# Row sums folded and moved, z blocks reordered at a pass boundary: a two-pass graph layer on one core

## The edit

For row blocks 9 to 15 VectorE folds the sums of four row groups into one before TensorE adds them over the partitions, and the sums of blocks 10 to 15 stand one to four known tiles before the end of their block. ScalarE and VectorE no longer wait for the end of the first pass before the second. The second pass takes blocks 0 to 9 and then 14, 13, 12, 11, 10, and the lags of the z steps are shorter. The norms of late blocks are stored by DMA straight to SBUF, those of the first five go through DRAM early. Row tile 0 of the similarities starts with column pairs 0 to 3, 6 and 7; the z of block 10 is made between them, and pairs 4 and 5 come last. The low parts of z blocks 11 to 14 are first kept in another buffer and moved by GpSimd.

```diff
+        zu_bank = [zz[1][:, 0:W], zz[1][:, W:ZP]] * (C // 2 - 1) + [zz[1][:, 0:W], ab[1][:, :]]
+        zt_bank = [zz[2][:, 0:W], zz[2][:, W:ZP]] * (C // 2 - 1) + [zz[2][:, 0:W], ab[0][:, :]]
+        sqt_bank = [zz[0][:, 0:P]] * (C - 2) + [ab[1][:, 0:P]] * 2
...
+        FOLD = 9
+        def sums_place(ib):
+            return {10: 1, 11: 2, 12: 3, 13: 3, 14: 4, 15: 4}.get(ib, 0)
+        SECOND = list(range(10)) + [14, 13, 12, 11, 10]
+        MOVED = {11: 7, 12: 8, 13: 9, 14: 10}
+        second_tiles = [(i, k) for i in SECOND for k in range(i + 1, C)]
...
+        ZS = [C - 1] + SECOND
+        z_from = [1] + [last_second[i] for i in SECOND]
+        BULK = 5
+        END = SECONDS + 9
+        PAIRS0 = [0, 1, 2, 3, 6, 7, 4, 5]
...
-            for h in range(2):
-                for q in range(4):
-                    row = 32 * q + h
-                    sp.dma_start(sqrow[row:row + 1].bitcast(F32),
-                                 sq_dram[h:h + 1].rearrange("o (c q w) -> o c q w", q=4, w=W)[:, :, q]
-                                 ).then_inc(sqrow_in, 16)
...
-            act.wait_ge(used, FIRSTS)
-            act.wait_ge(hs_low_made, C - 1)
-            act.wait_ge(rs_ready, C)
             for m in range(END):
+                if m == 1:
+                    keep(C - 1)
+                    act.wait_ge(hs_low_made, C - 1)
                 if m < SECONDS:
...
                     if m < C - 1:
+                        act.wait_ge(used, used_at[place_of(C - 1, m + 1)] + 1)
                         split_h(m + 1)
...
-                for q in z_at(m, 6):
+                for q in z_at(m, 5):
                     square_z(q)
-                for q in z_at(m, 7):
+                for q in z_at(m, 6):
                     copy_z(q)
-                for q in z_at(m, 11):
+                for q in z_at(m, 8):
                     copy_sqt(q)
+            for n, p in enumerate(PAIRS0):
+                if n == 3:
+                    act.wait_ge(z_moved, len(MOVED))
+                copy_v(0, p, n)
+                if n == 1:
+                    square_z(C - 1)
+                if n == 2:
+                    copy_z(C - 1)
+                if n == 3:
+                    copy_sqt(C - 1)
...
+            def fold(ib):
+                total = sums[:, ib % 2]
+                dve.wait_ge(summed, (ib + 1) * C)
+                step(dve.tensor_tensor(total[:, 0:HW], total[:, 0:HW], total[:, HW:TW], ALU.add))
+                dve.tensor_tensor(total[:, 0:W], total[:, 0:W], total[:, W:HW], ALU.add).then_inc(folded, 1)
...
                 for q in z_at(m, 2):
                     add_second(q)
-                for q in z_at(m, 5):
+                for q in z_at(m, 4):
                     make_z(q)
-                for q in z_at(m, 8):
+                for q in z_at(m, 6):
                     low_z(q)
-                for q in z_at(m, 9):
                     split_sq(q)
+            add_second(C - 1)
+            make_z(C - 1)
+            split_sq(C - 1)
+            low_z(C - 1)
...
+            def add_rows(ib):
+                rows = JT if ib < FOLD else 1
...
+                for s in range(JT):
+                    for r in range(rows):
...
+            for ib in range(C):
+                order = first_order(ib)
+                for pair in order[0:len(order) - sums_place(ib)]:
+                    first_tile(*pair)
+                add_rows(ib)
+                for pair in order[len(order) - sums_place(ib):]:
+                    first_tile(*pair)
             first_tile(C - 1, C - 1)
...
             for m in range(END):
                 if m < SECONDS:
                     second_tile(m, *second_tiles[m])
+                for q in z_at(m, 1):
+                    times_w1(q)
                 for q in z_at(m, 3):
-                    times_w1(q)
+                    turn_z(q)
                 for q in z_at(m, 5):
-                    turn_z(q)
-                for q in z_at(m, 8):
                     turn_sq(q)
...
-            pe.wait_ge(sqrow_in, 16 * 8)
...
+            for n, p in enumerate(PAIRS0):
+                if p == 6:
+                    turn_sq(C - 1)
+                    pe.wait_ge(sq_stored[0], 32 * 7)
+                    pe.wait_ge(sq_stored[1], 32 * 7)
+                    pe.wait_ge(z_moved, len(MOVED))
+                if p == 4:
+                    pe.wait_ge(sq_stored[0], 32 * 8)
+                    pe.wait_ge(sq_stored[1], 32 * 8)
+                    pe.wait_ge(zl_ready, C)
+                if p % 2 == 0:
+                    norms(n, range(2 * p, 2 * p + 4), sq_first)
+                similar_to(0, p, n)
+                if n == 0:
+                    times_w1(C - 1)
+                if n == 2:
+                    turn_z(C - 1)
```

More of the change, by code:

```diff
@@ L63, in sem @@
             return ctx.enter_context(nc.semaphore(name))
+        with ExitStack() as norms_only:
+            sq_first = sb("sq_first", [P, C // 4, W], F32R, norms_only)
         acc = sb("acc", [P, N])
@@ L145, in gnn_kernel @@
         rs_bank = [zz[0][:, 0:JT], zz[0][:, W:W + JT]]
-        zu_bank = [zz[1][:, 0:W], zz[1][:, W:ZP]]
-        zt_bank = [zz[2][:, 0:W], zz[2][:, W:ZP]]
-        sqt_bank = zz[0][:, 0:P]
+        zu_bank = [zz[1][:, 0:W], zz[1][:, W:ZP]] * (C // 2 - 1) + [zz[1][:, 0:W], ab[1][:, :]]
+        zt_bank = [zz[2][:, 0:W], zz[2][:, W:ZP]] * (C // 2 - 1) + [zz[2][:, 0:W], ab[0][:, :]]
+        sqt_bank = [zz[0][:, 0:P]] * (C - 2) + [ab[1][:, 0:P]] * 2
         tail_bank = [zz[0][:, 0:W], zz[0][:, W:ZP], ab[0][:, :], ab[1][:, :]]
@@ L188, in gnn_kernel @@
         sq_stored = [sem(f"sq_stored{i}") for i in range(2)]
-        sqrow_in = sem("sqrow_in")
+        sq_bulk_in = sem("sq_bulk_in")
+        sqrow_made = sem("sqrow_made")
+        folded = sem("folded")
+        z_moved = sem("z_moved")
         hh_ready = sem("hh_ready")
@@ L265, in gnn_kernel @@
         FIRSTS = len(first_list)
-        second_tiles = [(i, k) for i in range(C - 1) for k in range(i + 1, C)]
+        FOLD = 9
[4 more added lines that the diff above has]
+        second_tiles = [(i, k) for i in SECOND for k in range(i + 1, C)]
         SECONDS = len(second_tiles)
         last_second = {i: m for m, (i, k) in enumerate(second_tiles)}
-        ZS = [C - 1] + list(range(C - 1))
-        z_from = [1] + [last_second[i] for i in range(C - 1)]
-        END = SECONDS + 14
+        ZS = [C - 1] + SECOND
[3 more added lines that the diff above has]
+        PAIRS0 = [0, 1, 2, 3, 6, 7, 4, 5]
         def z_at(m, lag):
-            return [q for q in range(C) if z_from[q] + lag == m]
+            return [q for q in range(C - 1) if z_from[q] + lag == m]
         def slot1(s):
@@ L380, in _ @@
                 sp.dma_start(slot1(s), at[i, k].rearrange("p r w -> p (r w)")).then_inc(a_loaded[s], 16)
-            for q in range(2):
-                sp.wait_ge(sq_stored[q], 32 * (C // 2))
-            sp.wait_ge(second_done, 2 * SECONDS)
-            for h in range(2):
-                for q in range(4):
-                    row = 32 * q + h
-                    sp.dma_start(sqrow[row:row + 1].bitcast(F32),
-                                 sq_dram[h:h + 1].rearrange("o (c q w) -> o c q w", q=4, w=W)[:, :, q]
-                                 ).then_inc(sqrow_in, 16)
-            sp.wait_ge(zz_ready, 1)
+            sp.wait_ge(zz_ready, NP + 1)
             for i in range(SMALL * GI):
@@ L505, in _ @@
             high_rows_of(C - 1)
-            keep(C - 1)
             def high_second(m, h):
@@ L529, in copy_z @@
                 act.wait_ge(zt_ready, q + 1)
-                act.activation(zTH[:, ib * W:(ib + 1) * W], zt_bank[q % 2], ACT.Copy).then_inc(zh_ready, 1)
+                act.activation(zTH[:, ib * W:(ib + 1) * W], zt_bank[q], ACT.Copy).then_inc(zh_ready, 1)
             def copy_sqt(q):
@@ L536, in copy_sqt @@
                     act.wait_ge(sq_stored[q % 2], 32 * (q // 2))
-                act.activation(sqT[0:2 * JT, q % 2], sqt_bank[0:2 * JT, :], ACT.Copy).then_inc(sqt_copied, 1)
+                act.activation(sqT[0:2 * JT, q % 2], sqt_bank[q][0:2 * JT, :], ACT.Copy).then_inc(sqt_copied, 1)
                 act.wait_ge(sqt_copied, q + 1)
+                if q == BULK:
+                    act.wait_ge(zu_ready, BULK)
                 for h in range(2):
-                    act.dma_start(sq_dram[h:h + 1, ib * W:(ib + 1) * W].rearrange("o (s w) -> (o s) w", w=P),
-                                  sqT[h * JT:(h + 1) * JT, q % 2].bitcast(F32)).then_inc(sq_stored[q % 2], 16)
-            act.wait_ge(used, FIRSTS)
-            act.wait_ge(hs_low_made, C - 1)
-            act.wait_ge(rs_ready, C)
+                    own = sqT[h * JT:(h + 1) * JT, q % 2].bitcast(F32)
+                    row = 32 * (ib % 4) + h
+                    if q < BULK:
+                        act.dma_start(sq_dram[h:h + 1, ib * W:(ib + 1) * W].rearrange("o (s w) -> (o s) w", w=P),
+                                      own).then_inc(sq_stored[q % 2], 16)
```

(143 more changed lines are left out.)

## The computation

```python
h = relu(layernorm(x))                       # x: 8192 x 128, adj: 8192 x 8192
def lap_mul(A, x):
    d = 1.0 / sqrt(sum(A, axis=-1))
    return d[:, None] * (A @ (d[:, None] * x))
z = leaky_relu(lap_mul(adj, h) @ W1 + b1, 0.1)
sq = sum(z * z, axis=-1)
d2 = maximum(sq[:, None] + sq[None, :] - 2.0 * (z @ z.T), 0.0)
S = exp(-sqrt(d2 + 1e-10) / 2.0)
S = where(rank of S in its row < 4, S, 0.0)
out = x + lap_mul(S + adj, h) @ W2 + b2
```

## Where the time went without the edit

| what | us |
|---|---|
| median of 3 runs (2880.52 to 2888.17) | 2887.94 |
| profiled execution: its time / its span | 2876.98 / 2875.1 |
| busy: TensorE / VectorE / ScalarE / GpSimd | 2628.8 / 2486.4 / 1534.4 / 918.2 |
| TensorE busy from 560 to 680 us of the span | 120.00 of 120 |
| row sums of one block on TensorE (32 matmuls), blocks 12 to 14 | 3.63 |
| one tile of the second pass on TensorE: 12 matmuls, 0.233 apart | 2.8 |
| high half of a tile on ScalarE / low half on VectorE, mean of one | 1.06 / 1.22 |
| maximum / index search of one row tile on VectorE | 8.68 / 8.69 |

### Profiler output for the unedited kernel

How to read it: one execution, slowest core, us unless ns; L and a number is a source line. 1 busy time by engine, 2 the same in 40 slices (tenths; PEclk the granted TensorE clock), 3 DMA queues, 4 the chain that set the end, 5 groups by cost and what they waited for, 6 DMA issues and landing times. The chain is left out here.

```text
span 2875.1 us, 30313 instructions
## 1 busy us (share of the span) xinstructions
PE 2628.8 (91%) x10760; PEld 1831.3 (64%) x10760; DVE 2486.4 (86%) x1502; ACT 1534.4 (53%) x2292; POOL 918.2 (32%) x741
## 2 busy tenths in 40 slices
PE   1468899999899997988999999999999989999998
PEld 1234444544587775665777677777777756878877
DVE  7898989676488996899999999989999996878887
ACT  1211200000477775445676666666666746878876
POOL 0000000000000000001555555546555516888883
PEclk9677899999899998998999999999999999999999
DMA  9999999987599993001333333323332349999997
GB/s 402 421 422 412 422 421 407 361 312 286 202 358 354 350 350 134 19 0 37 109 120 109 111 116 111 117 96 131 104 122 103 119 140 370 394 388 392 392 384 288
DMA packets 151942, 710.71 MB, mean 247 GB/s; under 512 B 20400, under 2 KB 20784, under 8 KB 83184
## 3 DMA queue, kind: packets, MB, share of 16 engines
q1 hardware_dynamic: 137152, 671.22, 60.3%
q0 software_dynamic: 12944, 33.18, 3.4%
q10 hardware_dynamic: 1696, 4.39, 0.4%
HBM read 696.06 MB, written 12.65 MB: 246 GB/s over the span
## 5 line engine op out<-in xcount | busy, mean ns | idle before, releaser
L564 ACT ACTIVATE v<-zz 128x1024 f32<-128x1024 f32 x512 | 524.5, 1027 | 451.3 <-PE zz L1164 407.0
L717 POOL TENSOR_TENSOR itL<-ringS,itH 128x512 fp32r<-128x512 f32 x384 | 493.4, 1292 | 349.8 <-ACT itH L571 348.2
L936 DVE MAX8 top<-v 128x8 f32<-128x8192 f32 x64 | 555.8, 8684 | 25.8 <-ACT v L564 25.7
L942 DVE FIND_INDEX8 idx<-top,v 128x8 uint32<-128x8192 f32 x64 | 555.8, 8685 | 0.0
L995 DVE TENSOR_TENSOR tL<-ringT,tH 128x1024 fp32r<-128x1024 f32 x300 | 361.4, 1250 | 97.1 <-ACT tH L629 93.0
L1162 PE MATMUL zz<-zTH 128*128 128x512 f32 x1024 | 438.1, 428 | 0.0
L1164 PE MATMUL zz<-zTH,zTL 128*128 128x512 f32 x1024 | 408.3, 399 | 0.0
L1163 PE MATMUL zz<-zTL,zTH 128*128 128x512 f32 x1024 | 406.3, 397 | 0.0
L780 POOL DMA_INDIRECT nbr<-hs_dram,I x256 | 340.8, 1331 | 88.4 <-issue 82.2
L629 ACT ACTIVATE tH<-ringT 128x1024 fp32r<-128x1024 f32 x300 | 306.5, 1054 | 72.9 <-DMA ringT<-adj_in 36.3
L868 DVE TENSOR_TENSOR sL<-v,sH 128x1024 fp32r<-128x1024 f32 x240 | 285.8, 1222 | 47.8 <-ACT sH L512 43.5
(11 more groups left out here) (135 smaller groups left out, 3969.6 us busy)
## 6 DMA issues: line engine op xcount, KB each, us to landing
v<-adj_in SPq DMA_DIRECT2D x240, 1024.0 KB, 7.4
ringT<-adj_in SPq DMA_DIRECT2D x160, 1024.0 KB, 7.7
ring<-adj_in SPq DMA_DIRECT2D x120, 1024.0 KB, 15.1
ringS<-adj_in SPq DMA_DIRECT2D x384, 256.0 KB, 3.0
own_tile<-adj_in SPq DMA_DIRECT2D x16, 1024.0 KB, 12.2
v<-x_in ACTq DMA_DIRECT2D x8, 512.0 KB, 8.4
h_dram<-v POOLq DMA_DIRECT2D x8, 512.0 KB, 8.4
xr<-x_in SPq DMA_DIRECT2D x16, 256.0 KB, 6.7
```

Source lines behind the costliest of these rows:

```text
L564: act.activation(v[:, (t % 2) * N + p * ZP:(t % 2) * N + (p + 1) * ZP], zz[(t * NP + p) % 3][:, :], ACT.Copy).then_inc(v_copied, 1)
L717: pool.tensor_tensor(itL[:, i % HL], ringS[:, i % RS], itH[:, i % HL].bitcast(F32), ALU.subtract).then_inc(lo_ready, 1)
L936: dve.max(top8[:, t % BLK], v[:, (t % 2) * N:(t % 2 + 1) * N]).then_inc(maxed, 1)
L942: dve.max_index(idx8[:, t % BLK], top8[:, t % BLK], v[:, (t % 2) * N:(t % 2 + 1) * N]).then_inc(top_found, 1)
```

## Expected

TensorE was taken to set the pace from the middle of the first pass, VectorE to bound the similarities, which pass a shift on. With 46 us gained and 39 lost, 2881 us was likeliest, range 2848 to 2904.

## Measured

Faster: a run takes 0.62% less time than it did.

| | before | after |
|---|---|---|
| median of 13 runs, us | 2885.70 | 2864.74 |
| lowest to highest, us | 2876.82 to 2892.27 | 2856.53 to 2883.93 |
| ratio, with its 95% interval | | 0.9938 (0.9919 to 0.9956) |
| span of the profiled execution, us | 2875.1 | 2858.9 |

A forecast was written before the change was run, and what follows sets the result against it.

The forecast's parts named there:

- these three places: First pass, pass boundary and second pass end gain, 46 us in all; shorter lags inside the second pass lose 39 us.
- both signs: 46 us gained in the first pass, boundary and second pass end; 39 us lost to the shorter lags.
- First pass and boundary: Up to the second pass's start: 11 us less by folded row sums, 15 us less at the boundary.
- the fold of the row sums: First pass: a quarter of the sum matmuls, some 2.7 us less per block over four TensorE-bound blocks, 11 us.
- the early place of the sums with the loosened waits: Pass boundary: sums four tiles earlier leave about 0.9 us of sums and a 3.4 us diagonal tile; 15 us less.
- End of the second pass: Last accumulation to first maximum: 38.7 us falls to 18; after z work moved ahead and bubble, 20 us less.
- z work moved ahead: Second pass end: some 5.5 us of z work moves ahead of the last accumulation.
- bubble: Second pass end: about 4 us of bubble goes.
- Second pass: Shorter lags make TensorE wait for VectorE: 2.8 us more per block, 31 us over eleven, 39 with short last blocks.
- The way to be slower: Second pass: 1.7 us stalls also drop the clock, 2 us more per eleven blocks; 2906 us; chance of slower 0.30.
- The third pass: Behind the similarities: no term of its own; the VectorE-bound similarity stage was said to pass a shift on.

## Looking back

### Why the prediction was right in kind and too cautious in size

The main cause of the outcome: the change gains 53.6 us in the first pass and at the end of the second, 31.2 and 22.4, and gives 31.3 back inside the second pass, where its shorter lags let TensorE arrive at the z steps before VectorE has made their input. With the old lags put back for the first ten z blocks alone, the kernel took 2842.29 us, 22 less than the changed kernel's 2864.74 and 1.4% less than the one before. Of the 31.3 us that run shows 24.0 to be the lags; the other 7, the z work that used to follow the pass and the waits of the last five blocks, were not separated. The prediction named these three places and both signs; its balance of 46 gained and 39 lost, 7 us net, was measured as 53.6 and 31.3, which is 22.3 us at the first maximum and 21 by the medians.

- **First pass and boundary: 26 us forecast, 31.2 measured; this term was mis-sized, and divided wrongly.** The forecast gave the fold of the row sums 11 us, 2.7 us in each of the four blocks that TensorE alone bounds, and the early place of the sums with the loosened waits 15. With each folded sum matmul done four times, the second pass started at 747.74 instead of 724.19, so the fold is worth 23.5 us. With the fold and the sums in their old place it started at 727.40, so the early place is worth 3.2. With neither the fold nor the early place, the loosened waits cut the stretch between the end of the last sums and the second pass from 12.7 to 8.8 us, 3.9. These make 30.6 of the 31.2 us. One part came out at twice its forecast and the other two at half of theirs, so that the term as a whole came near is luck. The 2.7 us per block were right (3.63 against 0.95), but all seven folded blocks gave them, some 19 us, and the clock, which the forecast left out here, gave more: with the sum matmuls repeated TensorE was busy 27.5 us longer up to the second pass, 9 more than their count, at a mean granted clock of 0.96 instead of 0.99, and 4 us of waits went in turn.
- **End of the second pass: 38.7 us to 18 forecast, 16.3 measured.** The count of the steps was right within 2 us. (The forecast's parts for this place, 38.7 less 18, less 5.5 of z work moved ahead, plus 4 of bubble, give 19 us and not its 20.) With the last z made ahead of row tile 0 again this stretch took 27.7 us, so half of the 22.4 us gained here is the overlap with six column pairs; the other half was not divided further.
- **Second pass: 40.5 us longer forecast (39 for the lags, 5.5 for z work moved ahead, 4 of bubble off), 31.3 measured; the loss per wait was mis-sized.** The mechanism, what stands behind a low half that itself waits for the tile before last, is what the rows show: 1.38 us of standstill ahead of a transposed z while the next tile's halves lie ready. But the waits were 1.3 us for z (12.9 us in 10 waits from 755 to 1080), 0.7 for the norms and 0.34 for the sum, where the forecast had 1.7, 1.1 and 0.4. With the old lags the pass took 375.5 us instead of 399.6, 2.4 us for each of the ten z blocks where the forecast had 2.8. Of these 24 us the waits of TensorE that the profile lists account for some 19, 32.1 against 12.8; the rest is not among them. By the Trainium skill (page "PSUM — Partial Sum Buffer", section "Engine vs sequencer instructions") matmuls start and complete in program order; the trace agrees, as the ready tile stays behind the waiting transposes for 1.38 us.
- **The way to be slower, a clock that falls with every wait for z, did not happen, and what it leaned on was misread.** From 760 to 1124 us the granted clock was 1.00 with some 28 us of such waits, none over 1.7 us. (The forecast's price for this way, 2906 us, lay above its own range.) It took the slow diagonal tile at the old boundary, 6.21 us instead of 3.60, for the work of a stall of 2.90 us. In the kernel before the clock fell ahead of that stall, inside the sums, with TensorE busy (stretch; length, busy time of TensorE, weight loads, VectorE, ScalarE and GpSimd with their counts; granted clock, DMA share, GB/s):

```profile
738.00:740.00 2.00, 2.00 (x20) 1.99 (x18) 0.00 (x0) 0.00 (x0) 0.00 (x0) 1.00 0.00 0
740.00:742.70 2.70, 2.64 (x15) 2.55 (x14) 0.02 (x1) 0.00 (x0) 0.00 (x0) 0.58 0.00 0
742.70:745.50 2.80, 0.00 (x0) 0.00 (x0) 0.98 (x6) 1.55 (x6) 0.00 (x0) 0.50 0.00 0
```

With the fold and the sums in their old place the same stall had the clock at 1.00, and the 2 us behind it had 0.66; whether the stall alone did that was not tried.

- **The third pass was taken as unchanged.** It took 500.5 us before and 507.9 after in the profiled executions, and from 501 to 510 in the five kernels that alter one part of the change. What moves it was not tried.

### What to carry to other kernels

A lag between engines that share a loop is a budget: count, from the wait that starts the producer's step to the consumer's arrival, every instruction that stands in between in program order, and shorten only the lags whose budget is positive. The diff shows it: before, only the transpose of the norms stood one tile ahead of the step that makes its input (8 against 9), and it was the one z step that TensorE waited for from 760 to 1100 us, 4.1 us in 10 waits; the change puts all three there (1 against 2, 3 against 4, 5 against 6), and all three wait. Here long lags for the first ten blocks and short ones for the last five were worth 22 us more than short ones throughout. A change with a gain and a loss of the same size deserves to have its parts timed alone, since the net hides that one of them should not be kept.

### What the runs showed of the hardware that was not expected

TensorE's clock fell without an idle gap. Behind 32 matmuls of one column, during which TensorE was busy throughout, the mean granted clock was 0.71 and 0.72 in two stretches of 3 us, between the levels of 1.2 and 2.4 GHz, and 1.00 after them, and four tiles took 15.68 us instead of 13.98; behind 8 such matmuls at the same place it stayed at 1.00. In the kernel before, it was 0.83 from 680 to 690 us, behind the sums that end at 681.4, and 1.00 around. It did not fall each time: behind the 32 that end at 574.7 us it was 1.00. The Trainium skill (page "TensorE: Matmul & The Clock Gate", section "What's actually happening") says that a throttled clock is the default and that activity releases it; these rows agree in that the clock came back under the tiles behind; they also show that an engine with no idle time in the profile can lose it.
